# Weight pieces moved to where their rests will lie, four under way, and split at the heads of slots

## The diff under test

There are three parts. A piece from the third on is moved straight into the memory where its rest will lie, rounded from there, and the subtraction writes its result over it; four pieces may be under way where there were two. In the two attentions the split of piece s + 2 stands at the head of slot s and no longer at its end (at the head of slot 1 there are two, pieces 2 and 3, and none in slot 0); in the last part ACT rounds the two pieces of a slot ahead of its four steps, and DVE subtracts one at the end of step 0 and one at the end of step 1. At the start of the first attention the moves of x and of pieces take turns in SP's queue, where all eight of x came first.

```diff
     STAGES = 2
+    WINDOW = 4
...
+    def whole(self, n):
+        _, _, place, src = self.list[n]
+        return self.stage[:, n, 0:src.shape[1]] if n < self.STAGES else place
+
     def load(self, eng, first, last):
         for n in range(first, min(last, len(self.list))):
-            src = self.list[n][2]
-            if n >= self.STAGES:
-                eng.wait_ge(self.split, n - self.STAGES + 1)
-            eng.dma_start(self.stage[:, n % self.STAGES, 0:src.shape[1]], src).then_inc(self.moved[n % self.STAGES], 16)
+            if n >= self.WINDOW:
+                eng.wait_ge(self.split, n - self.WINDOW + 1)
+            eng.dma_start(self.whole(n), self.list[n][3]).then_inc(self.moved[n % self.WINDOW], 16)
...
         @block.sync                                  # start of the first attention
         def _(sp):
-            for q in range(X_PARTS):
-                t = TILES // X_PARTS
-                sp.dma_start(c.x[:, q * t:(q + 1) * t, :], c.dram["x"][:, q * t:(q + 1) * t, :]).then_inc(c.x_in[q], 16)
+            load_x(c, sp, 0)
+            for q in range(1, 4):
+                if q < 3:
+                    pieces.load(sp, Pieces.STAGES + q - 1, Pieces.STAGES + q)
+                load_x(c, sp, q)
...
             if cross:                                # SP in the attentions
                 context(0)
-            pieces.load_rest(sp)
+            else:
+                for q in range(4, X_PARTS):
+                    pieces.load(sp, q, q + 1)
+                    load_x(c, sp, q)
+            pieces.load_rest(sp) if cross else pieces.all_split(sp)
...
                 if at := lagged(b, s, 0, PAIRS):     # DVE in the attentions
+                    if not late(b, 1) and s:
+                        pieces.rest(nc, dve, s + AHEAD - (s == 1), s + AHEAD + 1)
                     take_q(at[0], at[1])
...
-                if not late(b, 1):
-                    if not cross:
-                        measure(s)
-                    pieces.rest(nc, dve, s + AHEAD, s + AHEAD + 1)
+                if not late(b, 1) and not cross:
+                    measure(s)
...
                 if at := lagged(b, s, 0, PAIRS):     # ACT in the attentions
+                    if not late(b, 1) and s:
+                        pieces.round(nc, act, s + AHEAD - (s == 1), s + AHEAD + 1)
                     if cross:
                         round_q(at[0], at[1])
                     take_kv(at[0], at[1])
...
-                if not late(b, 1):
-                    pieces.round(nc, act, s + AHEAD, s + AHEAD + 1)
...
                     if ahead and k >= 2:             # DVE in the last part, inside the steps k
                         norm(ahead[0], ahead[1], k - 2)
+                    if not late(b, 2) and k < 2:
+                        n = 2 * (STEPS * b + s) + AHEAD + k
+                        pieces.rest(nc, dve, n, n + 1)
...
-                if not late(b, 2):
-                    n = 2 * (STEPS * b + s) + AHEAD
-                    pieces.rest(nc, dve, n, n + 2)
...
                     take_qk(now[0], s)               # ACT in the last part
+                if not late(b, 2):
+                    n = 2 * (STEPS * b + s) + AHEAD
+                    pieces.round(nc, act, n, n + 2)
                 for k in range(K):
...
-                if not late(b, 2):
-                    n = 2 * (STEPS * b + s) + AHEAD
-                    pieces.round(nc, act, n, n + 2)
...
-            return [ctx.enter_context(nc.sbuf_tensor(f"{name}_{n}", [P, *shape], F32R)) for n in ("rounded", "rest")]
+            rounded = ctx.enter_context(nc.sbuf_tensor(f"{name}_rounded", [P, *shape], F32R))
+            arriving = ExitStack()
+            whole = arriving.enter_context(nc.sbuf_tensor(f"{name}_whole", [P, *shape], F32))
+            arriving.close()
+            return [rounded, ctx.enter_context(nc.sbuf_tensor(f"{name}_rest", [P, *shape], F32R)), whole]
```

More of the change, by code:

```diff
@@ L89, with all_split @@
     STAGES = 2
+    WINDOW = 4
     def __init__(self, nc, ctx, tag, stage, list):
         self.stage, self.list = stage, list
-        self.moved = [ctx.enter_context(nc.semaphore(f"{tag}_moved{n}")) for n in range(self.STAGES)]
+        self.moved = [ctx.enter_context(nc.semaphore(f"{tag}_moved{n}")) for n in range(self.WINDOW)]
         self.rounded = ctx.enter_context(nc.semaphore(f"{tag}_rounded"))
         self.split = ctx.enter_context(nc.semaphore(f"{tag}_split"))
+    def whole(self, n):
+        _, _, place, src = self.list[n]
+        return self.stage[:, n, 0:src.shape[1]] if n < self.STAGES else place
     def load(self, eng, first, last):
         for n in range(first, min(last, len(self.list))):
-            src = self.list[n][2]
-            if n >= self.STAGES:
-                eng.wait_ge(self.split, n - self.STAGES + 1)
-            eng.dma_start(self.stage[:, n % self.STAGES, 0:src.shape[1]], src).then_inc(self.moved[n % self.STAGES], 16)
+            if n >= self.WINDOW:
+                eng.wait_ge(self.split, n - self.WINDOW + 1)
+            eng.dma_start(self.whole(n), self.list[n][3]).then_inc(self.moved[n % self.WINDOW], 16)
+    def all_split(self, eng):
+        eng.wait_ge(self.split, len(self.list))
     def load_rest(self, eng):
         self.load(eng, self.STAGES, len(self.list))
-        eng.wait_ge(self.split, len(self.list))
+        self.all_split(eng)
     def round(self, nc, act, first, last):
         for n in range(first, min(last, len(self.list))):
-            high, _, src = self.list[n]
-            act.wait_ge(self.moved[n % self.STAGES], 16 * (n // self.STAGES + 1))
-            nc.scalar.copy(high, self.stage[:, n % self.STAGES, 0:src.shape[1]]).then_inc(self.rounded, 1)
+            act.wait_ge(self.moved[n % self.WINDOW], 16 * (n // self.WINDOW + 1))
+            nc.scalar.copy(self.list[n][0], self.whole(n)).then_inc(self.rounded, 1)
     def rest(self, nc, dve, first, last):
         for n in range(first, min(last, len(self.list))):
-            high, low, src = self.list[n]
             dve.wait_ge(self.rounded, n + 1)
-            nc.vector.tensor_tensor(low, self.stage[:, n % self.STAGES, 0:src.shape[1]], high.bitcast(F32),
+            nc.vector.tensor_tensor(self.list[n][1], self.whole(n), self.list[n][0].bitcast(F32),
                                     ALU.subtract).then_inc(self.split, 1)
@@ L130, in product3, with load_x, constants @@
     return nc.tensor.matmul(out, sl, mh, start=False, stop=stop, **kw)
-def constants(nc, c, load_first):
+def load_x(c, sp, q):
+    part = slice(q * MEASURED, (q + 1) * MEASURED)
+    sp.dma_start(c.x[:, part, :], c.dram["x"][:, part, :]).then_inc(c.x_in[q], 16)
+def constants(nc, c, pieces, load_first):
     with nc.semaphore("s_zero") as filled, nc.semaphore("s_const") as const_ready, \
@@ L2606, in attention_pieces @@
             src = dram[f"{tag}_w"]
-            pieces[tag].list += [(w[0][:, n], w[1][:, n], src[:, n]) for n in range(8)]
-        pieces["c0"].list += [(None, None, dram["c0_w"][:, n]) for n in range(Pieces.STAGES)]
+            pieces[tag].list += [(w[0][:, n], w[1][:, n], w[2][:, n], src[:, n]) for n in range(8)]
+        pieces["c0"].list += [(None, None, None, dram["c0_w"][:, n]) for n in range(Pieces.STAGES)]
         def load_c0(sp):
@@ L2623, in load_first @@
                 load_a0(act)
-            constants(nc, c, load_first)
-            attention(nc, c, "a0", pieces["a0"], w, load_c0, causal=True,
+            constants(nc, c, pieces["a0"], load_first)
+            attention(nc, c, "a0", pieces["a0"], w[:2], load_c0, causal=True,
                       bias={"q": a0["bq"], "k": a0["bk"], "v": a0["bv"]}, bo=a0["bo"])
@@ L2632, in program @@
             f0_src += [flat(dram["f0_w1"][:, e]), flat(dram["f0_w2"][:, e])]
-        pieces["f0"].list += [(None, None, src) for src in f0_src]
+        pieces["f0"].list += [(None, None, None, src) for src in f0_src]
         room_f0 = ctx.enter_context(ExitStack())
@@ L2644, in program @@
             attention_pieces("c0", w)
-            attention(nc, c, "c0", pieces["c0"], w, load_f0, cross=True)
+            attention(nc, c, "c0", pieces["c0"], w[:2], load_f0, cross=True)
         l1_qk = small[:, 0:1024].rearrange("p (t h c m) -> p t h c m", t=2, h=2, c=DC)
@@ L2662, in program @@
             pieces["f0"].list[:] = [(*place, src) for place, src in zip(places, f0_src)]
-            routed_experts(nc, c, "f0", pieces["f0"], w1, w2, gate, f0["b1"], f0["b2"], f0["norm"], load_l1)
+            routed_experts(nc, c, "f0", pieces["f0"], w1[:2], w2[:2], gate[:2], f0["b1"], f0["b2"], f0["norm"], load_l1)
         room_f0.close()
         f1_src = [flat(dram[name][:, n]) for name in ("f1_val", "f1_out") for n in range(8)]
-        pieces["f1"].list += [(None, None, src) for src in f1_src]
+        pieces["f1"].list += [(None, None, None, src) for src in f1_src]
         with ExitStack() as room:
@@ L2688, in program @@
         w_val = halves(ctx, "f1_val", [8, DC, 512])
```

(4 more changed lines are left out.)

## The program it belongs to

```python
x = x + attn0(layernorm(x))            # 16 heads of 64, causal, biases      -> stage a
x = x + xattn0(layernorm(x), ctx)      # 16 heads of 64, mask                -> stage c
x = x + ffn0(layernorm(x))             # 8 experts of 512, top 2             -> stage f (first)
x = x + attn1(layernorm(x))            # linear attention, 16 heads of 16
x = x + xattn1(layernorm(x), ctx)      # 16 heads of 16
x = x + ffn1(layernorm(x))             # 8 heads of 64, value and output experts -> stage f (last)
```

## Where the time went without the edit

| | before |
|---|---|
| median of 3 runs | 3783.88 us (3781.94 to 3784.45) |
| profiled execution | 3783.43 us, its span 3781.7 us |
| PE busy | 3496.0 us (92%) |
| DVE busy | 2803.2 us (74%) |
| ACT busy | 2071.5 us (55%) |
| DMA | 109.69 MB, mean 29 GB/s |

### Profiler output for the unedited kernel

How to read it: one execution, slowest core, us unless ns; L and a number is a source line. 1 busy time by engine, 2 the same in 40 slices (tenths; PEclk the granted TensorE clock), 3 DMA queues, 4 the chain that set the end, 5 groups by cost and what they waited for, 6 DMA issues and landing times. The chain is left out here.

```text
span 3781.7 us, 91841 instructions
## 1 busy us (share of the span) xinstructions
PE 3496.0 (92%) x28546; PEld 2916.6 (77%) x28546; DVE 2803.2 (74%) x8974; ACT 2071.5 (55%) x6494; POOL 392.5 (10%) x574
## 2 busy tenths in 40 slices
PE   7999999889999999429978989999799999999999
PEld 6888888778888888229966766676588888888887
DVE  6666666667777777746659977888788888888886
ACT  5777777667777777325545548888432223222232
POOL 0000000000000000251158402222000000000000
PEclk9999999999999999759989999999899999999999
DMA  3000000010000000442221000000200000000000
GB/s 102 0 0 0 0 0 0 23 46 11 11 11 11 11 11 7 152 152 78 78 64 43 21 17 20 22 22 17 82 32 9 16 8 17 8 11 14 8 14 9
DMA packets 56108, 109.69 MB, mean 29 GB/s; under 512 B 8368, under 2 KB 27184, under 8 KB 55728
## 3 DMA queue, kind: packets, MB, share of 16 engines
q1 hardware_dynamic: 46656, 80.72, 6.8%
q0 software_dynamic: 8464, 26.22, 2.1%
q10 hardware_dynamic: 864, 1.19, 0.1%
HBM read 72.46 MB, written 35.65 MB: 29 GB/s over the span
## 5 line engine op out<-in xcount | busy, mean ns | idle before, releaser
L2339 DVE TENSOR_TENSOR f_zgT<-f_zT,f_ps_g 128x512 fp32r<-128x512 f32 x512 | 327.3, 681 | 14.1 <-PE f_ps_g L2171 10.0
L687 ACT ACTIVATE c_pr<-c_sm,c_nmx 128x256 f32<-128x256 f32 x512 | 254.4, 498 | 150.5 <-DVE c_nmx L519 150.5
L128 PE MATMUL f_ps_out<-f_out_rounded,f_zgT 128*128 128x256 f32 x1024 | 295.3, 288 | 0.0
L129 PE MATMUL f_ps_out<-f_out_rest,f_zgT 128*128 128x256 f32 x1024 | 289.4, 283 | 0.0
L130 PE MATMUL f_ps_out<-f_out_rounded,f_zgT 128*128 128x256 f32 x1024 | 288.0, 281 | 0.0
L2292 DVE TENSOR_TENSOR f_gv<-f_ps_v,f_gm 128x512 f32<-128x512 f32 x256 | 175.5, 686 | 143.6 <-PE f_ps_v L130 143.5
L687 ACT ACTIVATE a_pr<-a_sm,a_nmx 128x128 f32<-128x128 f32 (+1 forms) x512 | 227.1, 444 | 100.1 <-DVE a_nmx L519 100.1
L519 DVE CUSTOM_DVE_ANT_0 a_sm<-a_ps_s,causal 128x128 f32<-128x128 f32 (+1 forms) x512 | 152.4, 354 | 161.4 <-PE a_ps_s L385 161.4
L519 DVE CUSTOM_DVE_ANT_0 c_sm<-c_ps_s,c_mask 128x256 f32<-128x256 f32 x512 | 186.5, 420 | 92.4 <-PE c_ps_s L385 92.2
L2428 ACT ACTIVATE f_pr<-f_sm,f_nmx 128x128 f32<-128x128 f32 (+1 forms) x256 | 114.9, 449 | 190.7 <-DVE f_nmx L2312 190.7
L2437 ACT COPY f_prT<-f_ps_t 128x256 f32<-128x256 f32 x128 | 47.9, 374 | 304.3 <-PE f_ps_t L2140 304.3
(11 more groups left out here) (403 smaller groups left out, 11370.6 us busy)
## 6 DMA issues: line engine op xcount, KB each, us to landing
f_slot_rows<-f_run POOLq DMA_DIRECT2D x1, 9216.0 KB, 34.5
f_rows<-f_slot_rows SPq DMA_DIRECT2D x72, 128.0 KB, 2.0
f_slot_out<-f_y SPq DMA_DIRECT2D x72, 128.0 KB, 1.9
c_ctx_stage<-in_ctxT SPq DMA_DIRECT2D x32, 256.0 KB, 2.8
small<-in_f_w SPq DMA_DIRECT2D x16, 512.0 KB, 3.9
x_sb<-in_x SPq DMA_DIRECT2D x8, 512.0 KB, 9.0
small<-in_c_w SPq DMA_DIRECT2D x8, 512.0 KB, 3.9
c_mask_stage<-in_mask SPq DMA_DIRECT2D x16, 256.0 KB, 3.0
```

Of the source, the lines that this page charges most:

```text
L128: nc.tensor.matmul(out, sh, mh, start=start, stop=False, **kw)
L129: nc.tensor.matmul(out, sh, ml, start=False, stop=False, **kw)
L687: last = nc.scalar.activation(pr[:, r, i, 0:n], sm[:, j, i, 0:n], ACT.Exp, bias=nmx[:, j, i:i + 1], scale=-1.0, accum_out=sums[:, r, i:i + 1])
L2339: last = nc.vector.tensor_tensor(zgT[:, k % 2, r], zT[:, s % 2, r, :].bitcast(F32).unsqueeze(1).broadcast_to([P, 2, S]), ps_g[:].rearrange ...
```

## Measured

New time over old: 0.9934, so faster.

| | before | after |
|---|---|---|
| median | 3784.16 us (3781.43 to 3790.19, 6 runs) | 3760.36 us (3758.31 to 3761.51, 6 runs) |
| ratio, 95% interval | | 0.9934 (0.9922 to 0.9947) |
| span of the profiled execution | 3781.7 us | 3758.8 us |

The account below looks back on a forecast made before the run. The prediction took the kernel, where the change acts, as bound by no engine but by the order of its waits. It summed 12 us (attentions) and 4 us (last part) to 16 us off 3783.9, or 3768 us, range 3757 to 3779.

Parts of the forecast that it names:

- the nine waits: PE's waits for rests of weight pieces, three in each attention and three in the last part: 25.0 us in all.
- 16 us: Total gain forecast: 12 us in the two attentions plus 4 us in the last part.
- the term of the attentions: Both attentions: 17.8 us of waits, less 2.5 us and 3 us given back, counted as 12 us gained.
- what new waits would take back: Attentions: 2.5 us back for two subtractions together ahead of slot 1's evictions, and an estimated 3 us for next waits.
- the 4 us: Last part: of 7.2 us of PE's waits only some 4 come back, as DVE is busy 64.6 of 70 us.
- The granted clock: First 60 us of the two attentions: named as 0.89 and 0.83, with no term in the sum.
- The strongest counter-argument: Attentions and last part: splits at slot heads hold up evictions, 32 us against 25 won, giving 3791 us; slower had chance 0.05.
- Nothing from the moves: Moves of pieces and x: the forecast sum had no term for them.
- In the first expert part: First expert part: PE waits for scattered rows and not for weights, so nothing was counted.

## Review

### Why the prediction was right, and where its sizes were off

**The main cause.** A piece of weights was split (rounded by ACT, subtracted by DVE) at the end of the slot before the one that needed it, behind all the other work of that slot in both engines' order. Splitting it a slot's work earlier, at the head of that slot, removed the nine waits of PE for rests, 25.0 us. With this new order alone, on the old staging buffers and with two pieces under way, the kernel took 3762.47 us beside 3785.91 before; with the new moves alone (pieces straight to the place of their rests, four under way, x and pieces in turn) it took 3784.83.

The Trainium skill says in "TensorE: Matmul & The Clock Gate", section "Architectural detail: the array is 16× 32×32, not 1× 128×128", that the queues of ACT and DVE are strictly first in, first out. The traces agree: with the moves alone the pieces could arrive earlier, four under way, and PE still waited 25.9 us (8.7, 10.1 and 7.1) for the rests, since the splits kept their place in the order.

**That the nine waits would go was right.** The prediction took them as the amount at stake, 17.8 us in the attentions and 7.2 in the last part. After, the trace has none of them.

**That 16 us would be left of them came out at 17.2, but not term by term.** This is the fall of PE's idle time in the starts of the first attention, the second and the last part: 8.0, 7.7 and 1.5 us, where 12 were forecast for the two attentions together and 4 for the last part. The total is close because the term of the attentions was too small and that of the last part too large.

**In the attentions, what new waits would take back was over-sized.** The prediction gave 2.5 us back for two subtractions standing together in slot 1, and 3 us for the next waits in turn. Of the 17.8 us, 15.7 came back as less idle time. With the new order alone, and x still ahead of the pieces in SP's queue, it was 14.3 us (6.6 and 7.8), so the order itself gave 3.5 back and not 5.5. In the second attention the waits for queries grew from 1.1 to 3.5 us: 0.57 us of this was behind the two subtractions, and the rest is the next wait in turn. In the first attention they were 5.0 us before, 7.0 with the new order alone, and 5.2 after the whole change.

**In the last part, the 4 us were met by luck.** Its start got 4.7 us shorter, but only 1.5 us of that is idle time; 3.2 us is matmuls that ran faster. Of the 7.2 us of waits for rests, 5.7 came back as other waits: 3.9 us for the row maxima, which had been none, and 1.4 us more for the products that DVE hands to the output. The prediction expected a smaller return because DVE is nearly full there. DVE's 77.7 busy us of 85.9 fit that, and the subtractions stand in its queue among that work, but no run took DVE's load away, so this reason is argued. With that part's splits alone at their old place the waits for row maxima were gone, those for rests were back at 7.2 us, and its start took 89.8 us against 85.9 after the whole change.

**The granted clock was left out of the sum, and it is its largest miss: 9.7 us.** The same matmuls were busy for 64.4 us before and 61.2 after in the start of the first attention, 73.7 and 70.5 in the second, and 119.3 and 116.2 in the first 130 us of the last part. The granted clock rose from 0.92 to 0.98, from 0.89 to 0.92 and from 0.93 to 0.96. It is at half, 1.2 GHz, or at full, 2.4 GHz, and a matmul of 256 columns follows the one before by 0.21 us in the first case and 0.12 in the second. In the first attention before, the clock fell to half at 22 us, after PE had stood still for 2.51 us, and stayed there to 32 us (0.50 in the rows of 22.4 to 32.4 us). After, it fell at 28 us, after 2.52 us of standing still, and was back at full before 32 us. The first matmuls of both kernels (before 15.4 us, and 17.5 us after the change) follow each other by 0.21 us as well, though the rows of the clock read 1.00 there. The prediction named 0.89 and 0.83 for the attentions and gave them no price. Less idle time and the higher clock came together in these starts; that the one brought the other is argued, as no run changed one alone.

The Trainium skill's page "TensorE: Matmul & The Clock Gate", section "What's actually happening", says that the throttled state is the default and that activity releases it. In the starts of the two attentions the traces agree: every kernel with the new order there has less idle time and a higher clock (0.94 to 0.98 and 0.91 to 0.93) than before (0.92 and 0.89). It is no full account of the clock: in the last part with its splits at the old place the idle time in the first 130 us was 12.7 us at 0.95, and before it was 11.3 at 0.93.

**What offset the excess.** 26.9 us gained in three starts (17.2 of idle time and 9.7 of busy time) became 22.9 us in the span: 4.0 us were lost elsewhere, 3.2 of them in two stretches with unchanged instructions and a lower granted clock (0.91 against 0.95 and 0.98 against 1.00). No term stood for them. So the total, 3760.4 us, lies inside the range of 3757 to 3779 with two unpriced amounts in it, 9.7 us of clock and 4.0 us of losses, that partly cancel.

**The strongest counter-argument** was that splits at the heads of slots hold up the evictions that PE needs next, by 1.23 us each and 32 us in all. In the attentions its premise fails: before, the subtraction at the end of a slot stood directly ahead of the next slot's eviction of the queries already (758.55 and 759.70 us for slot 2), so only slot 1 got one more, and none of the others did. What the new order changed is for which piece it is done. In the last part, where the subtractions moved in among the steps, the effect is real: the 3.9 us of waits for the row maxima.

**Nothing from the moves** is what the prediction's sum held, as it priced no term for them. For moving pieces straight to the place of their rests and having four under way that was right: with the splits at their new place and all of x ahead of the pieces in SP's queue, the kernel took 3763.42 us with these two and 3762.47 without. For letting the moves of x and of pieces take turns in that queue it missed 3.0 us: with x ahead of the pieces again, and all else as after, the start of the first attention took 81.7 us against 78.7, as ACT stood still 2.61 us for piece 2 to arrive, and PE 3.78 us for the queries of slot 1 behind it, against 1.27.

**In the first expert part** the prediction counted nothing, and its pieces' new way gained nothing: its start took 149.1 us against 148.8.

### What to carry to other kernels

When PE waits for a small preparation by another engine, look at the engine's order before its inputs: if the engine worked on something not yet due, moving the preparation ahead can pay, and more buffers were worth nothing here while it asked for the data late. Once it does ask earlier, look at what stands ahead of the data in the DMA queue. Count which wait ends last once the removed one is gone: here 25.0 us of removed waits left 17.2 us less idle time, and in the part where DVE was nearly full only 1.5 of 7.2. And where the granted clock is below 1, give it a term of its own: here 9.7 us of busy time went along with 17.2 us of idle time. Last, look at what stood in the new place before: a subtraction at the end of one slot and one at the head of the next hold up the same eviction.

### What was not expected of the hardware

The last 56.5 us of the part before the last took 58.4 us after, with 42.7 us of busy PE before and 44.6 after, at a granted clock of 0.95 and 0.91, though none of its instructions was changed and PE was idle for 13.8 us in both; the three other kernels with the attentions in the new order had 58.2 us there, and the one with the old order 56.4. Why the clock falls there in the one and not in the other is open.
